# An attention block with adaptive layer norm: separate rings for scores and weights, all minima taken from PSUM, and the two halves of an output summed by transfers and projected as 64-row tiles

**Profile.** One profiled execution on the slowest core, in us unless ns is written; L12 is line 12 of the kernel. 1 busy time (PEld: TensorE's weight loads), 2 busy tenths in 40 slices (PEclk: granted clock), 3 DMA queues, 4 the chain that ended last, 5 costly groups with the idle time before them and its releaser, 6 DMA issues. The chain is left out here.

```text
span 1497.8 us, 64444 instructions
## 1 busy us (share of the span) xinstructions
PE 1384.6 (92%) x26885; PEld 920.2 (61%) x26885; DVE 1339.0 (89%) x1587; ACT 1028.7 (69%) x1683; POOL 512.1 (34%) x490
## 2 busy tenths in 40 slices
PE   6599999999999999999999999999999999884597
PEld 3256666666666666666666666666666665553476
DVE  8398999999999999999999999999999998997886
ACT  4477777777777777777777777777777777672353
POOL 4312232223222332233222322232223322457786
PEclk8799999999999999999999999999999999996798
DMA  6525554455554444455555544544444544520000
GB/s 198 152 59 128 132 128 123 119 125 123 123 124 119 115 117 115 108 120 133 130 126 131 128 123 119 124 123 124 123 120 113 119 113 105 128 59 1 0 28 28
DMA packets 138884, 165.84 MB, mean 111 GB/s; under 512 B 21696, under 2 KB 100736, under 8 KB 138832
## 3 DMA queue, kind: packets, MB, share of 16 engines
q1 hardware_dynamic: 136848, 160.21, 43.2%
q0 software_dynamic: 1840, 4.52, 1.2%
q10 hardware_dynamic: 144, 0.39, 0.1%
HBM read 9.85 MB, written 4.19 MB: 9 GB/s over the span
## 5 line engine op out<-in xcount | busy, mean ns | idle before, releaser
L715 ACT ACTIVATE scores<-scores,low 128x1024 f32<-128x1024 f32 x512 | 587.2, 1147 | 345.6 <-DVE low L774 340.9
L787 DVE STREAM_TRANSPOSE p_turned<-scores 128x2048 f32<-128x2048 f32 x256 | 589.8, 2304 | 0.0
L774 DVE CUSTOM_DVE_ANT_0 scores<-s_ps,strip 128x1024 f32<-128x1024 f32 x384 | 459.9, 1223 | 118.0 <-PE s_ps L895 68.1
L895 PE MATMUL s_ps<-k_set,q_set 32*64 32x512 f32 x8192 | 538.5, 602 | 28.1 <-DMA k_set<-stage 15.8
L914 PE MATMUL o_ps<-p_turned,v 32*64 32x256 f32 x16384 | 477.4, 376 | 6.3 <-ACT y_out L702 6.2
L914 PEld LDWEIGHTS o_ps<-p_turned,v 32*64 32x64 f32 x16384 | 420.8, 132 | 95.2 <-issue 52.4
L626 POOL TENSOR_TENSOR y_out<-y_out,row_inv 128x512 f32<-128x512 f32 x128 | 133.0, 1039 | 733.1 <-ACT y_out L702 733.1
L895 PEld LDWEIGHTS s_ps<-k_set,q_set 32*64 32x64 f32 x8192 | 193.2, 132 | 216.4 <-issue 138.5
L629 POOL TENSOR_TENSOR x_sb<-x_sb,y_out 128x512 f32<-128x512 f32 x128 | 163.8, 1279 | 10.2
L762 DVE TENSOR_REDUCE low<-scores 128x1 f32<-128x1024 f32 x128 | 155.7, 1216 | 1.4 <-ACT scores L743 1.4
L854 PEld LDWEIGHTS o_ps<-wout_gated,o_t 128*128 128x128 f32 x1024 | 123.2, 194 | 47.1 <-issue 40.3
(11 more groups left out here) (117 smaller groups left out, 719.6 us busy)
## 6 DMA issues: line engine op xcount, KB each, us to landing
q_set<-stage SPq DMA_DIRECT2D x512, 64.0 KB, 2.1
k_set<-stage SPq DMA_DIRECT2D x512, 64.0 KB, 2.0
v<-v_stage SPq DMA_DIRECT2D x64, 384.0 KB, 4.9
h_unit<-hT SPq DMA_DIRECT2D x32, 512.0 KB, 5.2
v<-v_stage SPq DMA_DIRECT2D x32, 512.0 KB, 3.4
v<-v_stage SPq DMA_DIRECT2D x64, 256.0 KB, 4.7
v<-v_stage SPq DMA_DIRECT2D x64, 128.0 KB, 4.5
x_sb<-x_in SPq DMA_DIRECT2D x4, 512.0 KB, 6.7
```

Source lines behind the costliest of these rows:

```text
L715: nc.scalar.activation(scores[:, r, :], scores[:, r, :], ACT.Exp, scale=scale, bias=low[:, r:r + 1], accum_out=row_sum[:, s:s + 1]).then_i ...
L774: nc.vector.tensor_tensor_reduce(out=scores[:, r, :], in0=s_ps[:, s % SLOTS, :], in1=strip[a][:, first:first + T], scale=-1.0, scalar=BIG, ...
L787: nc.vector.transpose(p_turned[:, run, i % QT:i % QT + 2, :].rearrange("p s k -> p (s k)"), scores[:, i % SCORE_RING:i % SCORE_RING + 2, : ...
L895: last = nc.tensor.matmul(s_ps[DH * side:DH * side + DH, t % SLOTS, half * HALF:(half + 1) * HALF], q_set[a][rows, dims, at:at + DH], k_se ...
```

**Timings so far.**

| what | before |
|---|---|
| time, median of 3 | 1498.48 us (1496.04 to 1499.9) |
| the profiled execution | 1499.66 us, span 1497.8 us |
| TensorE busy | 1384.6 us (92%) |
| VectorE busy | 1339.0 us (89%) |
| ScalarE busy | 1028.7 us (69%) |
| GpSimd busy | 512.1 us (34%) |

**Task.**

```python
def _L0_attn_ref(x, w_qkv, w_out, rel_bias):
    b, t, _ = x.shape                      # 4, 1024, 128
    h, dh = (HEADS, DIM_HEAD)              # 16, 64
    scale = dh ** (-0.5)
    qkv = x @ w_qkv.T
    qkv = qkv.reshape(b, t, dh, 3, h).transpose(3, 0, 4, 1, 2)
    q, k, v = (qkv[0], qkv[1], qkv[2])
    scores = jnp.einsum('bhid,bhjd->bhij', q, k) * scale
    rel = jnp.arange(t)[None, :] - jnp.arange(t)[:, None] + (t - 1)
    bias = rel_bias[rel]
    scores = scores + bias.transpose(2, 0, 1)[None]
    attn = jax.nn.softmax(scores, axis=-1)
    out = jnp.einsum('bhij,bhjd->bhid', attn, v)
    out = out.transpose(0, 2, 1, 3).reshape(b, t, h * dh)
    return out @ w_out.T
...
x = L0_attn_x
mod = (_silu(L0_c) @ L0_wmod).reshape(L0_c.shape[0], 6, 1, -1)
sa, ca, ga, sb, cb, gb = (mod[:, 0], mod[:, 1], mod[:, 2], mod[:, 3], mod[:, 4], mod[:, 5])
...
h = _layernorm(x, axis=-1) * (1 + ca) + sa
x = x + ga * _L0_attn_ref(h, L0_attn_w_qkv, L0_attn_w_out, L0_attn_rel_bias)
h = _layernorm(x, axis=-1) * (1 + cb) + sb
x = x + gb * _L0_ffn_ref(h, L0_ffn_w_gate, L0_ffn_w_up, L0_ffn_w_down)
return x
```

**Modification.** The scores and the exponentials no longer share a ring: VectorE writes the biased scores to `scores`, now of two slots, and ScalarE writes the exponentials to a new ring of four, `weights`, which the transpose reads. All 16 steps of a unit go through the instruction that adds the bias and takes the minimum straight from PSUM; ScalarE copies no scores. The copy of a finished output to `o_t` moves from ahead of the next step's exponentials to between the two exponentials of the step in which it was multiplied. After it GpSimd issues two transfers that add one half of 64 partitions of `o_t` onto the other, in each direction for one half of the row tiles (`sum_outputs`), and the projection contracts 64 partitions for each row tile, alternating between the upper and the lower rows and between two PSUM banks (`write_outputs`).

```diff
--- before.py
+++ after.py
@@ -55,8 +55,6 @@
 V_TRANSFERS = 2 * QUADS - 1
 
 
-COPIED = (3,5,)
-
 PV_STEPS = {4: (1, 0, 7), 6: (1, 7, 16), 12: (0, 0, 7), 14: (0, 7, 16)}
 
 PIECES = ((0, "v", 0, 0, 0), (0, "v", 1, 1, 0), (2, "y", 0, 2, -1), (2, "y", 1, 3, -1),
@@ -145,6 +143,14 @@
     if s in (0, QT) and not live(u, s - STEPS // 2 - 1):
         return None
     return {0: 2 * u - 2, QT: 2 * u - 1, STEPS: 2 * u, LAST_PV + 2: 2 * u + 1}.get(s)
+
+
+def multiplied_behind(u, s):
+
+
+    if s == QT - 2 and not live(u, -1):
+        return None
+    return {QT - 2: 2 * u - 1, STEPS - 2: 2 * u, LAST_PV: 2 * u + 1}.get(s)
 
 
 def run_at(u, s, steps):
@@ -163,21 +169,10 @@
     return run, 2 * (u if run == 0 or s >= STEPS else u - 1) + run
 
 
-def copied_by_act(u, s):
-
-    return s % QT in COPIED
-
-
-def copies(u, s):
-
-
-    return 2 * len(COPIED) * u + sum(1 for t in range(s + 1) if copied_by_act(u, t))
-
-
 def summed(u, s):
 
 
-    return (STEPS - 2 * len(COPIED)) * u + sum(1 for t in range(s + 1) if not copied_by_act(u, t))
+    return STEPS * u + s + 1
 
 
 def ln2_batch(u, s, when):
@@ -488,7 +483,8 @@
         wout_pair = sbuf("wout_pair", [P, 2, D])
         wout_gated = sbuf("wout_gated", [P, 2 * D])
         strip = [sbuf(f"strip{a}", [P, STRIP]) for a in range(2)]
-        scores = sbuf("scores", [P, SCORE_RING, T])
+        scores = sbuf("scores", [P, SLOTS, T])
+        weights = sbuf("weights", [P, SCORE_RING, T])
         low = sbuf("low", [P, SCORE_RING])
         row_sum = sbuf("row_sum", [P, STEPS])
         row_inv = sbuf("row_inv", [P, 2, QT])
@@ -522,12 +518,15 @@
         v_placed = sem("v_placed")
         scored = [sem(f"scored{slot}") for slot in range(SLOTS)]
         biased = sem("biased")
+
         copied = sem("copied")
         largest = sem("largest")
+
         exped = sem("exped")
         turned = sem("turned2")
         pv_done = sem("pv_done")
         o_t_done = sem("o_t_done")
+        o_summed = sem("o_summed")
         inverted = sem("inverted")
         y_copied = sem("y_copied")
         y_order = sem("y_order")
@@ -628,6 +627,15 @@
                     pool.wait_ge(added, group + Y_BUFFERS)
                     nc.gpsimd.tensor_tensor(tiles, tiles, y, ALU.add).then_inc(added, 1)
 
+                def sum_outputs(run):
+
+                    pool.wait_ge(o_t_done, run + 1)
+                    for half in range(2):
+                        own, other = (slice(DH * h, DH * h + DH) for h in (half, 1 - half))
+                        tiles = slice(half * GROUP, half * GROUP + GROUP)
+                        nc.gpsimd.dma_start(o_t[own, tiles, :], o_t[other, tiles, :],
+                                            accum_op=ALU.add).then_inc(o_summed, 16)
+
                 def load_weights(hp, parts, loaded, in_place):
                     nc.gpsimd.dma_start(w_pair[:, parts, :],
                                         wqkv_t[:, parts, hp * P:(hp + 1) * P]).then_inc(loaded, 16)
@@ -650,9 +658,10 @@
                         pool.wait_ge(piece_written, written(n, "v", 1))
                         load_weights(hp + 1, slice(2, 3), w_v_loaded, w_v_in_place)
                     if n > 0:
+                        sum_outputs(2 * n - 2)
                         residual(n - 1, 0)
-                    if n > 0:
                         residual(n - 1, 1)
+                        sum_outputs(2 * n - 1)
                     if n > LN2_UNIT:
                         ln2.modulate(nc.gpsimd, pool, n - LN2_UNIT - 1)
                     if n > LN2_UNIT + 1:
@@ -673,8 +682,10 @@
                         ln2.quantise(pool, n - LN2_UNIT - 1, 0)
                     if last_of_pair:
                         load_strip(hp + 1, 1)
+                sum_outputs(2 * UNITS - 2)
                 residual(UNITS - 1, 0)
                 residual(UNITS - 1, 1)
+                sum_outputs(2 * UNITS - 1)
                 ln2.quantise(pool, B - 3, 1)
                 ln2.modulate(nc.gpsimd, pool, B - 2)
                 residual(UNITS - 1, 2)
@@ -705,14 +716,12 @@
                     g = STEPS * u + s
                     r = s % SCORE_RING
                     scale = -1.0
-                    if copied_by_act(u, s):
-                        act.wait_ge(largest, copies(u, s))
-                        scale = 1.0
-                    else:
-                        act.wait_ge(biased, summed(u, s))
+                    act.wait_ge(biased, summed(u, s))
                     if s % QT == 0 and live(u, s - STEPS):
                         act.wait_ge(inverted, 2 * (u - 1) + s // QT + 1)
-                    nc.scalar.activation(scores[:, r, :], scores[:, r, :], ACT.Exp, scale=scale,
+                    if live(u, s - SCORE_RING):
+                        act.wait_ge(turned, STEPS * u + s - SCORE_RING + (2 if s % 2 == 0 else 1))
+                    nc.scalar.activation(weights[:, r, :], scores[:, s % SLOTS, :], ACT.Exp, scale=scale,
                                          bias=low[:, r:r + 1], accum_out=row_sum[:, s:s + 1]).then_inc(exped, 1)
 
                 def slot(u, s):
@@ -727,25 +736,18 @@
                             ln2.constants(act, b, half)
 
                 def double(u, s):
-                    run = output_at(u, s)
+
+                    if s < STEPS:
+                        exponential(u, s)
+                    for piece in pieces_at(u, s):
+                        evict(*piece)
+                    run = multiplied_behind(u, s)
                     if run is not None:
                         act.wait_ge(pv_done, 8 * run + 8)
                         nc.scalar.activation(
                             o_t[:, :, :].rearrange("p t (q c) -> p q t c", q=QUADS),
                             o_ps[:, :, 0:RUN_COLS].rearrange("p q (t c) -> p q t c", c=QUAD),
                             ACT.Copy).then_inc(o_t_done, 1)
-                    if s < STEPS and copied_by_act(u, s + 1):
-                        g = STEPS * u + s + 1
-                        r = (s + 1) % SCORE_RING
-                        act.wait_ge(scored[(s + 1) % SLOTS], 4 * (QT * u + s // 2) + 4)
-                        if live(u, s + 1 - SCORE_RING):
-                            act.wait_ge(turned, g - SCORE_RING + 1)
-                        nc.scalar.activation(scores[:, r, :], s_ps[:, (s + 1) % SLOTS, :], ACT.Copy).then_inc(copied, 1)
-
-                    if s < STEPS:
-                        exponential(u, s)
-                    for piece in pieces_at(u, s):
-                        evict(*piece)
                     if s < STEPS:
                         exponential(u, s + 1)
 
@@ -756,23 +758,17 @@
             @block.vector
             def _(dve):
                 def smallest(u, s):
-                    if copied_by_act(u, s):
-                        r = s % SCORE_RING
-                        dve.wait_ge(copied, copies(u, s))
-                        nc.vector.tensor_reduce(low[:, r:r + 1], scores[:, r, :], axis=AX.X, op=ALU.max,
-                                                negate=True).then_inc(largest, 1)
-                        return
                     g = STEPS * u + s
                     a, qt, r = s // QT, s % QT, s % SCORE_RING
                     if s % QT == 0:
                         dve.wait_ge(strip_ready[a], u // B + 1)
-                    if live(u, s - SCORE_RING):
-                        dve.wait_ge(turned, g - SCORE_RING + 1)
+                    if live(u, s - SLOTS):
+                        dve.wait_ge(exped, g - SLOTS + 1)
                     dve.wait_ge(scored[s % SLOTS], 4 * (QT * u + s // 2) + 4)
                     dve.sem_inc(dve_passed, 1)
                     first = min((QT - 1 - qt) * P, CORNER)
                     nc.vector.tensor_tensor_reduce(
-                        out=scores[:, r, :], in0=s_ps[:, s % SLOTS, :], in1=strip[a][:, first:first + T],
+                        out=scores[:, s % SLOTS, :], in0=s_ps[:, s % SLOTS, :], in1=strip[a][:, first:first + T],
                         scale=-1.0, scalar=BIG, op0=ALU.add, op1=ALU.min,
                         accum_out=low[:, r:r + 1]).then_inc(biased, 1)
 
@@ -785,7 +781,7 @@
                     if i % QT == 0 and live(u, i - STEPS):
                         dve.wait_ge(pv_done, 8 * (2 * (u - 1) + run + 1))
                     nc.vector.transpose(p_turned[:, run, i % QT:i % QT + 2, :].rearrange("p s k -> p (s k)"),
-                                        scores[:, i % SCORE_RING:i % SCORE_RING + 2, :].rearrange("p s k -> p (s k)")
+                                        weights[:, i % SCORE_RING:i % SCORE_RING + 2, :].rearrange("p s k -> p (s k)")
                                         ).then_inc(turned, 2)
 
                 def slot(u, s):
@@ -845,20 +841,25 @@
                             last = nc.tensor.matmul(out, h_unit[:, kt * P:(kt + 1) * P],
                                                     w_pair[:, 2, :].rearrange("p (a d) -> p a d", a=2),
```

(33 more changed lines are left out.)

**Predicted.** VectorE and TensorE were taken to pace each other at 39.7 us a unit, TensorE binding at the output multiplies once rings are separate. 1498 - 25 for the rings + 13 for late sums = 1486 us, range 1465 to 1510.

**Effect.** Change in run time: +8.4%.

| what | before | after |
|---|---|---|
| time, median | 1499.19 us (4 runs) | 1624.32 us (1622.72 to 1625.98, 4 runs) |
| ratio | | 1.0838 (95% interval 1.0816 to 1.086) |
| profiled execution | 1499.66 us, span 1497.8 | 1623.37 us, span 1621.6 |
| first to last transpose (attention) | 1285.3 us | 1374.0 us |
| last transpose to the first matmul of the feed-forward layer | 33.1 us | 51.7 us |

The change makes the kernel 8.4% slower. The last three lines are read from the starts of the transposes and of the first `gate_ps` matmul in the two timelines; 89 us of the 124 us that the spans differ by lie in the attention, 19 between the two stages and 17 in the feed-forward layer, whose code is the same.

What follows compares the result with a forecast made beforehand.

Steps and rivals of the forecast that it cites:

- Two issues and a landing like the strip's fit.: Sums before the output matmuls: two issues of about 0.6 us and a 2.27 us landing fit in about six microseconds.
- The landing itself: Transfers summing the outputs: each lands like the strip's load, 2.27 us after its issue.
- The last units, where GpSimd is busy, may add a little: End of the attention: sums may come late because GpSimd is busy; no size given.
- The seven late sums: First sum behind the v weights' load, seven times: matmuls 3.5 us late, about 1 us slack, giving back 10 to 18 us.
- 0.5 to 0.8 us less a unit: Attention units with separate rings: 38.9 to 39.2 us instead of 39.7, some 20 us in all.
- chained estimate: VectorE and TensorE chained step by step through a unit with separate rings: 38.9 to 39.2 us a unit.
- The output matmuls should halve, but they sit in steps with room: Output matmuls, 4.0 us a unit, halve as two row tiles run side by side, in steps where TensorE has room.
- The way to slower: Adding transfers land after twice a plain one's time; TensorE waits about 1 us twice a unit: 1530 us; chance of slower 0.26.

**Why the prediction was wrong.**

The prediction was 1486 us (1465 to 1510), and the kernel takes 1624. The main cause of the loss is the transfers that sum the outputs: with them alone taken out (and half of the keys missing from the outputs) the kernel took 1512 us, and with the projection put back to 128 rows as well 1510. They cost in three ways, which the runs separate. The times are medians, with the chips' differences of a few us in them; the last three columns are stages, in us, of the one profiled execution of each: from the first to the last transpose, from there to the first matmul of the feed-forward layer, and from there to the end.

| step | time | difference | attention | passage | feed-forward |
|---|---|---|---|---|---|
| kernel before | 1498.5 us | | 1285.3 | 33.1 | 114.5 |
| rings, minima from PSUM, early copy of the outputs, no transfers, projection over 128 rows | 1510.3 us | +12 | 1283.8 | 36.2 | 129.9 |
| the same, with transfers to a tile that nothing reads | 1564.3 us | +54 | 1332.5 | 39.2 | 123.9 |
| the whole change, with the first sum ahead of the v weights | 1581.8 us | +18 | 1335.6 | 51.0 | 127.0 |
| the whole change | 1624.3 us | +43 | 1374.0 | 51.7 | 131.3 |

**"Two issues and a landing like the strip's fit."** This step, by which the sums were to cost nothing outside seven units, failed first, and it was the largest miss: a transfer was priced only by its own landing, never by what it does to other transfers. In each unit, the output that is finished behind the seventh step is summed just when the SyncE queue places v, the first of the two transfers 1.3 us behind the first placement. Beside them that queue took 7.9 us over its seven v placements instead of 6.3, the 256 KB parts landed 6.2 us after issue instead of 4.6, and TensorE waited for v at step 12 and for k before the next unit's first scores. With the sums going where nothing reads them the kernel was still 54 us slower, 1.5 us a unit. It needs no sum: with none in the kernel, a 512 KB copy moved from SyncE's queue to ScalarE's, and so beside the last v placement, cost 27 to 34 us; that placement landed 7.2 us after its issue instead of 5.2. Taking the addition out of the idle transfers brought back only 10 to 20 of the 54 us. The Trainium skill says, on the page "DMA: Bandwidth & Descriptors", section "Issuing engines are not separate DMA queues", that transfers of the scalar, sync and gpsimd engines run on the same 16 DMA engines and interleave. The later landings in both runs, 4.6 to 6.2 us and 5.2 to 7.2 us, agree with it.

**The landing itself** was taken as 2.3 us, which was the wait for a 128 KB strip load behind the end of its issue; from the start of the issue such a load lands after 2.6 us. The adding transfers landed after 4.0 us in the median, and this median lies between two kinds: the two of a unit's first output after 2.9 and 3.8 us, the two of the second, beside the v placements, after 5.3 and 6.3, each with about 1.0 us of GpSimd to issue. Plain ones took 2.4 and 3.0, and 4.65 and 5.5 us, so most of the excess is the place and not the addition. TensorE did wait at most of the outputs, 0.4 to 1.5 us in the usual units, but there the wait cost next to nothing: with the order mended the usual unit takes 41.3 us, and 41.3 with transfers that nobody waits for, because these matmuls stand in steps where TensorE has room. Of the +18 us in the table, the attention has 3. Some 12 lie behind the last transpose, where TensorE stood still for 10.6 and 5.4 us for the sums of the last unit, against 1.4 us each with idle transfers; the first of these sums was issued behind GpSimd's work for the second norm. "The last units, where GpSimd is busy, may add a little" named this place, and left it out of the sum.

**The seven late sums** behind the load of the v weights were foreseen with the right cause and sized too low. I took them as 3.5 us late with 1 us of slack, 10 to 18 us in all. The seven units took 46.8 to 48.0 us against 41.3, 5.9 us more each: the sum's issues began 2.8 us after that of the weights, from there to TensorE's matmul passed another 4.5 us, TensorE stood still for 5.07 us in one of them and for 4.6 to 5.2 in all seven, and the granted clock fell from 1.00 to 0.81 in the mean of 12 us around it. Issued ahead of the load, the sums cost 42.5 us less (one run; the widest spread of a kernel here is 22 us, over 43 executions of the kernel before).

**"0.5 to 0.8 us less a unit" from the rings** was a sum over two engines where three resources take part. Without the transfers the unit stayed at 39.7 us. By the starts of the transposes, six of eight double steps did get shorter, 1.4 us together (sums of the medians). The one over the seventh step's multiply got 0.7 longer, 5.60 us instead of 4.89: TensorE takes 5.60 us there in both kernels, as the prediction had it, and with less lead VectorE now feels it. The one before a unit's first scores took the rest back, 6.09 us instead of 5.36: those scores wait for the last k placement, at the end of 24 transfers that SyncE's queue issues from the seventh step's multiply on. TensorE's own pace says the same: its double steps from 4 and from 8 fell from 5.21 to 4.96 and from 5.23 to 5.07 us, 0.4 together, and the one from 14 rose from 5.60 to 6.07. Before, this chain and TensorE were level, so almost no wait showed; the profile gave only 0.9 us of waiting for k in 1000 us. The place to look was the queue's own timeline. In the kernel before, the first head's k placements of one unit are

```profile
607.52 5.07 SPq L564 DMA_DIRECT2D k_set<-stage  x8
```

and its scores start at 614.57. Over the units, the issues end 1.6 us in the median ahead of the scores, and where TensorE waits for k, in the version without transfers, it is 1.5 us: so there was 0.1 us to spare. With one link of that chain left out (the copy of a batch's rows, so that its output is wrong) the unit fell from 39.7 to 39.3 us and the time by 15 us. So the rings, with the minima and the early copy, are worth 0.4 us a unit, and the queue took all of it back. The rest of the chained estimate, 38.9 to 39.2, did not come; TensorE's own 5.61 us over its longest step is in that estimate, and which of its other terms was too low stays open. The sum also took 25 us for this gain where its text has some 20; with 20 it would have been 1491.

**"The output matmuls should halve, but they sit in steps with room"** was right: 16 of them took 1.16 us instead of 1.95 to 2.05, and without transfers 64-row and 128-row tiles took 1511.7 and 1510.3 us. So the transfers bought nothing that could stand against their price.

**The way to slower** (an adding transfer lands after twice the time of a plain one, TensorE waits 1 us at both outputs of a unit, 1530 us) named the right part by the wrong mechanism: waits of about that size came, and the usual unit was no longer for them; what made it longer was the traffic.

**The feed-forward layer** was not thought of. Its code is unchanged, and it took 114.5 us before, 131.3 after and 124 to 132 in the other versions, so the +12 us of the table's first step lie there and in the passage to it, while the attention was 1.5 us shorter. VectorE's multiply of the quantised tiles, 128 x 256, points to the cause. VectorE and then GpSimd, before:

```profile
1442.90 0.42 DVE L1308 TENSOR_TENSOR hid_q<-hid,hid_scale 128x256 f32 x1
```

```profile
1441.95 0.95 POOL L1214 TENSOR_TENSOR hid_q<-hid,hid_scale 128x448 f32 x1 [0.43 <-POOL hid L1208]
1443.18 1.68 POOL L1205 TENSOR_TENSOR hid<-hid,hid_mag  x1 [0.28 <-ACT hid_mag L1269]
```

And in the version without transfers, with the projection over 128 rows:

```profile
1464.98 1.83 DVE L1306 TENSOR_TENSOR hid_q<-hid,hid_scale 128x256 f32 x1
```

```profile
1464.86 1.67 POOL L1203 TENSOR_TENSOR hid<-hid,hid_mag  x1 [1.70 <-ACT hid_mag L1267]
```

The same instruction takes 0.42 us where it is nearly done when GpSimd's addition starts, and 1.83 us where it starts 0.12 us after one, ending 0.28 us behind it. Over the layer its mean is 0.55 us before and 1.29 after. The 16 of them take 8.9 us together in the layer of 114.5 us, 15 to 16 us in the three versions whose layer takes 124, and 20 to 23 us in those where it takes 127 to 132. From one to the next pass about 5.2 us where they are short and 6 to 9 us where they are long. The Trainium skill, page "SBUF — State Buffer", section "SBUF: two separate sides", has the rule: a VectorE operation with two SBUF inputs and a GpSimd operation that reads SBUF hold their shared ports exclusively, whichever starts first. The rows agree with it in who is held up; the long multiply ends 0.28 us behind the addition, less than the 0.42 us that it takes alone. That this is what lengthens the layer is argued from these rows; no run changed it, and what in the entry to the layer picks the alignment was not tried either. The kernel before may fall into it too: four of its 43 executions took 1513 to 1515 us, the others 1492.5 to 1503, and none of the four has a trace. So the +12 us need not belong to the change.

**What to carry to other kernels.**

A transfer has two prices: its landing, and what it takes from the transfers already in flight. Before adding one, read the timeline of the DMA-issuing queue at that place; here placements filled it, and 256 KB more beside them, once a unit, with 256 KB at a quieter place, cost 1.5 us a unit with nobody waiting for them. Where two engines pace each other with little idle time, follow also the queue that feeds them over a whole round: a chain that is level with them shows no wait, and takes back what they gain. And a transfer that a busy engine waits for belongs ahead of waits that it does not need in its issuer's program order; one load in front of it, seven times, cost 43 us here.

**What was not expected of the hardware.**

- Adding transfers made 12080 packets where plain ones of the same bytes made 7984, took 8.2% against 5.2% of 16 engines' span with the rest of their queue, and landed after 4.1 instead of 3.4 us; GpSimd took 1.0 us to issue one, against 0.54. Beside the v placements both sorts took 1.7 to 1.9 times as long as away from them (5.3 and 6.3 us against 2.9 and 3.8 with the addition).
- A 512 KB copy landed 5.2 us after issue on SyncE's queue in its turn, and 7.2 us from ScalarE's queue beside it, and the v placement issued just behind it landed after 7.2 us instead of 5.2.
- One VectorE instruction took 0.42 or 1.83 us by how GpSimd's stood to it, and a whole stage with the same code took 115 us in one kernel and 124 to 132 in the others.
